# A graph transformer's residual stream kept with tokens on the partitions, and its layer norms done tile by tile

## The diff under test

The stream is kept as `x_rows` (125 tokens on the partitions x 10 tiles x 768). One new helper, `stage_rows`, does what a projection, its addition and the layer norms behind it did: for each tile of 125 tokens TensorE makes all 768 output features (two halves of 384 columns), VectorE adds them to the rows and takes mean and variance with bn_stats and bn_aggr, ScalarE takes the root, VectorE normalizes, TensorE turns the tile back, ScalarE copies it out. The steps of successive tiles overlap. The float32r split of the two last projections is gone: they are plain float32. Two norms have no projection ahead of them in their stage: the first reads the loaded rows, the second first turns the graph attention's output. The graph attention no longer adds to the stream. The graph convolution also gives rows, and sums its degrees on VectorE. The gate's logits and the store of the rows for the experts move into the last projection's stage.

```diff
@@ -122,7 +122,7 @@
                     sp.dma_start(edge_rows[:, n], e.rearrange("(r g e) -> r g e", g=EG, e=TT)).then_inc(loaded, 16)
                 sp.wait_ge(vec, 12)
                 sp.dma_start(loop_row[0:1, :], loop_i[:, :]).then_inc(ranged, 16)
-                sp.dma_start(g.ft[:, :, :, :].rearrange("p t k f -> p t (k f)"), x.rearrange("(t p) f -> p t f", p=TT)).then_inc(x_loaded, 16)
+                sp.dma_start(g.x_rows[:, :, :], x.rearrange("(t p) f -> p t f", p=TT)).then_inc(x_loaded, 16)
                 sp.wait_ge(x_loaded, 16)
...
     g.new_stage()
+    HALF = D // 2
+    two = z_rows is not None
+    norms = 2 if two else 1 if dst_T is not None or y_dram is not None else 0
...
+    LAG = norms + fold
     with ExitStack() as c:
-        x_rows = g.ft[:, :, :, :].rearrange("p t k f -> p t (k f)")
-        turned = g.sem("x_turned")
-        kept = g.sem("x_kept")
...
+                if linear is not None:
+                    w_of, b_of = linear["w"], linear["bias"]
...
+                    w_v = w_of.rearrange("(k f) m -> f k m", f=P)
+                    for k in range(kt):
+                        sp.dma_start(w_sb[:, k], w_v[:, k]).then_inc(w_loaded[k], 16)
+                    sp.dma_start(bias_wide[:, :], b_of.rearrange("(o m) -> o m", o=1).partition_broadcast(TT)).then_inc(bias_loaded, 16)
...
-                    if t >= 4:
-                        pe.wait_ge(kept, t - 3)
+                def sum_up(t):
+                    cols = slice(t * TT, (t + 1) * TT)
+                    if t >= 2:
+                        pe.wait_ge(raw_s if sigmoid else added, 2 * t - 2)
+                    if turn is not None:
+                        for k in range(KT):
+                            op = pe.transpose(ps[2 * (t % 2) + k // 3][0:TT, (k % 3) * P:(k % 3 + 1) * P], turn[:, k, cols], g.ident[:, :])
+                    else:
+                        for k in range(kt):
+                            if t == 0:
+                                pe.wait_ge(w_loaded[k], 16)
+                            for h, part in halves():
+                                op = pe.matmul(ps[2 * (t % 2) + h][0:TT, 0:HALF], linear["src"][:, k, cols], w_sb[:, k, part],
+                                               start=(k == 0), stop=(k == kt - 1))
+                    op.then_inc(summed, 1)
+
+                def turn_back(t):
+                    pe.wait_ge(flat_ready, t + 1)
+                    if t >= 2:
+                        pe.wait_ge(kept, t - 1)
+                        if gate is not None:
+                            pe.wait_ge(gate_kept, t - 1)
                     for k in range(KT):
-                        op = pe.transpose(ps[2 * (t % 4) + k // 3][:, (k % 3) * TT:(k % 3 + 1) * TT],
-                                          x_rows[:, t, k * P:(k + 1) * P], g.ident[0:TT, 0:TT])
+                        op = pe.transpose(ps[4 + 2 * (t % 2) + k // 3][:, (k % 3) * TT:(k % 3 + 1) * TT], flat[:, t % 3, k * P:(k + 1) * P],
+                                          g.ident[0:TT, 0:TT])
                     op.then_inc(turned, 1)
+
+                def gates(t):
+                    pe.wait_ge(kept, t + 1)
+                    for k in range(KT):
+                        op = pe.matmul(ps[5 + 2 * (t % 2)][0:wg.shape[2], 3 * TT:4 * TT], wg[:, k], y_tile[:, t % 2, k],
+                                       start=(k == 0), stop=(k == KT - 1))
+                    op.then_inc(gate_summed, 1)
+
+                if gate is not None:
+                    pe.wait_ge(gate_loaded, 16)
+                for s in range(NT + LAG + 1):
+                    if s < NT and source:
+                        sum_up(s)
+                    if norms and 0 <= s - LAG < NT:
+                        turn_back(s - LAG)
+                    if gate is not None and 0 <= s - LAG - 1 < NT:
+                        gates(s - LAG - 1)
+
...
+            @block.scalar
+            def _(act):
+                def bend(t):
+                    act.wait_ge(raw_s, 2 * t + 2)
+                    act.activation(raw[:, t % 2], raw[:, t % 2], ACT.Sigmoid, scale=2.0).then_inc(bent, 1)
+
+                def root(i, t):
+                    act.wait_ge(aggr[i], t + 1)
+                    act.activation(std[:, i, t:t + 1], mv[:, i, t, 1:2], ACT.Sqrt, bias=g.eps5[0:TT, 0:1]).then_inc(rooted[i], 1)
+
+                def keep(t):
+                    act.wait_ge(turned, t + 1)
+                    cols = slice(t * TT, (t + 1) * TT)
+                    if gate is not None and t >= 2:
+                        act.wait_ge(gate_summed, t - 1)
+                    for h in range(2):
+                        part = ps[4 + 2 * (t % 2) + h][:, 0:3 * TT].rearrange("p (k n) -> p k n", k=3)
+                        if gamma is not None:
+                            for k in range(3):
+                                op = act.activation(dst_T[:, 3 * h + k, cols], part[:, k], ACT.Identity,
+                                                    bias=gb[:, 1, 3 * h + k:3 * h + k + 1], scale=gb[:, 0, 3 * h + k:3 * h + k + 1])
+                        elif gate is not None:
+                            op = act.activation(y_tile[:, t % 2, 3 * h:3 * h + 3], part, ACT.Copy)
+                        else:
+                            op = act.activation(dst_T[:, 3 * h:3 * h + 3, cols], part, ACT.Copy)
+                    op.then_inc(kept, 1)
+
+                def keep_gates(t):
+                    act.wait_ge(gate_summed, t + 1)
+                    act.activation(logit[:, t * TT:(t + 1) * TT], ps[5 + 2 * (t % 2)][0:wg.shape[2], 3 * TT:4 * TT], ACT.Copy).then_inc(gate_kept, 1)
+
+                if gamma is not None:
+                    act.wait_ge(gb_loaded, 32)
+                for s in range(NT + LAG + 1 if norms else 0):
+                    if sigmoid and s < NT:
+                        bend(s)
+                    for i in range(norms):
+                        if 0 <= s - fold - i < NT:
+                            root(i, s - fold - i)
...
+                def before(t):
+                    if linear is not None and not sigmoid:
+                        dve.tensor_tensor(rows[:, t], rows[:, t], bias_wide[:, :], ALU.add).then_inc(biased, 1)
+
+                def add(t):
+                    dve.wait_ge(summed, t + 1)
+                    if sigmoid:
+                        if t >= 2:
+                            dve.wait_ge(added, 2 * t - 2)
+                        for h, part in halves():
+                            op = dve.tensor_tensor(raw[:, t % 2, part], ps[2 * (t % 2) + h][0:TT, 0:HALF], bias_wide[:, part], ALU.add)
+                            op.then_inc(raw_s, 1)
+                        return
+                    if linear is not None:
+                        dve.wait_ge(biased, t + 1)
+                    for h, part in halves():
+                        if times is not None:
+                            op = dve.scalar_tensor_tensor(out=rows[:, t, part], in0=ps[2 * (t % 2) + h][0:TT, 0:HALF], scalar=times,
+                                                          in1=rows[:, t, part], op0=ALU.mult, op1=ALU.add)
+                        else:
+                            op = dve.tensor_tensor(rows[:, t, part], rows[:, t, part], ps[2 * (t % 2) + h][0:TT, 0:HALF], ALU.add)
+                        op.then_inc(added, 1)
+
+                def fold_in(t):
+                    dve.wait_ge(bent, t + 1)
+                    for h, part in halves():
+                        dve.tensor_tensor(rows[:, t, part], rows[:, t, part], raw[:, t % 2, part], ALU.add).then_inc(added, 1)
+
+                def measure(i, t):
+                    of = rows if i == 0 else z_rows
+                    if i == 0 and (source or sigmoid):
+                        dve.wait_ge(added, 2 * t + 2)
+                    if i == 1:
+                        dve.wait_ge(normed[0], t + 1)
+                    for h, part in halves():
+                        dve.bn_stats(stats[:, i, t % 2, h], of[:, t, part]).then_inc(stats_s[i], 1)
+                    dve.wait_ge(stats_s[i], 2 * t + 2)
+                    dve.bn_aggr(mv[:, i, t], stats[:, i, t % 2]).then_inc(aggr[i], 1)
+
+                def normalize(i, t):
+                    of = rows if i == 0 else z_rows
+                    dve.wait_ge(rooted[i], t + 1)
+                    dve.reciprocal(rstd[:, i, t:t + 1], std[:, i, t:t + 1]).then_inc(inverted[i], 1)
+                    dve.wait_ge(inverted[i], t + 1)
+                    if i == norms - 1 and t >= 3:
+                        dve.wait_ge(turned, t - 2)
+                        if y_dram is not None:
+                            dve.wait_ge(y_stored[t % 3], 32 * (t // 3))
+                    to = flat[:, t % 3] if i == norms - 1 else z_rows[:, t]
+                    dve.tensor_scalar(to, of[:, t], mv[:, i, t, 0:1], rstd[:, i, t:t + 1], ALU.subtract, ALU.mult).then_inc(normed[i], 1)
+                    if gamma_rows is not None:
```

(206 more changed lines are left out.)

379 lines of the change are left out of this document (110 added, 269 removed).

## The computation

```python
def _layernorm(x, axis=-1, eps=1e-05):
    m = jnp.mean(x, axis=axis, keepdims=True)
    v = jnp.var(x, axis=axis, keepdims=True)
    return (x - m) / jnp.sqrt(v + eps)
...
    xn = _layernorm(x, axis=-1)
    x = x + _L0_gnn_ref(xn, ...) + _L0_mix_ref(xn[None], ...)[0]      # graph attention; linear attention, ends in out @ w_proj + b_proj
    x = x + _L0_ffn_ref(_layernorm(x, axis=-1)[None], ...)[0]         # one expert of 3, gelu(x @ W1 + b1) @ W2 + b2, times its score
    xn = _layernorm(x, axis=-1)
    x = x + _L1_gnn_ref(xn, ...) + _L1_mix_ref(xn[None], ...)[0]      # graph convolution; flow attention, ends in sigmoid(2.0 * (out @ W_proj + b_proj))
    x = x + _L1_ffn_ref(_layernorm(x, axis=-1)[None], ...)[0]
    return x
...
    def _L1_ffn_ref(x, ln1_g, ln1_b, ...):
        x = x + _attention(_layer_norm(x, ln1_g, ln1_b), qkv_w, qkv_b, proj_w, proj_b)
        xn = _layer_norm(x, ln2_g, ln2_b).reshape(B * N, C)
        moe_out = _moe_mlp(xn, gate_w, w1, b1, w2, b2).reshape(B, N, C)   # 2 experts of 8 for each token
        return x + moe_out
```

## Where the time went without the edit

| | |
|---|---|
| time, median of 3 | 3500.96 us |
| the profiled execution | 3497.98 us, span 3495.5 us, granted TensorE clock 0.936 of full |
| TensorE matmul busy | 2937.5 us, 84% of the span, 11318 instructions |
| VectorE busy | 1848.9 us, 53%, 2657 instructions |
| ScalarE busy | 832.4 us, 24%, 1364 instructions |
| DMA | 134.07 MB, mean 38 GB/s |

### One profiled run, no edit

How to read it: one execution, slowest core, us unless ns; L and a number is a source line. 1 busy time by engine, 2 the same in 40 slices (tenths; PEclk the granted TensorE clock), 3 DMA queues, 4 the chain that set the end, 5 groups by cost and what they waited for, 6 DMA issues and landing times. The chain is left out here.

```text
span 3495.5 us, 34988 instructions
## 1 busy us (share of the span) xinstructions
PE 2937.5 (84%) x11318; PEld 1937.3 (55%) x11319; DVE 1848.9 (53%) x2657; ACT 832.4 (24%) x1364; POOL 123.1 (4%) x126
## 2 busy tenths in 40 slices
PE   6888399985888859799999978699999999778996
PEld 4555276652343424455677765466666666655663
DVE  7786389951999940401165544446546545442113
ACT  1112111110555521110011112232232232232111
POOL 0000000000000000000000010100000000100113
PEclk9999699997999979899999979899999999888997
DMA  1000211102111100000101010000000000107225
GB/s 48 0 0 0 101 37 46 56 18 100 53 51 49 38 9 26 28 0 0 35 15 30 10 28 1 15 15 14 0 14 14 0 14 0 28 19 279 91 91 160
DMA packets 112440, 134.07 MB, mean 38 GB/s; under 512 B 23528, under 2 KB 93374, under 8 KB 112124
## 3 DMA queue, kind: packets, MB, share of 16 engines
q1 hardware_dynamic: 105733, 114.86, 10.0%
q0 software_dynamic: 6640, 18.32, 1.8%
HBM read 108.29 MB, written 24.79 MB: 38 GB/s over the span
## 5 line engine op out<-in xcount | busy, mean ns | idle before, releaser
L757 PE MATMUL bank<-gat_ring,ft_one 125*128 125x418 f32 x720 | 281.6, 530 | 74.5 <-DVE gat_ring L699 74.5
L1730 PE MATMUL bank<-att_prob,att_v 125*128 125x418 f32 x720 | 285.9, 513 | 2.7 <-ACT att_raw L1788 2.7
L1843 DVE TENSOR_REDUCE att_top<-bank 125x1 f32<-125x418 f32 x360 | 203.4, 588 | 143.8 <-PE bank L1702 139.2
L1795 ACT ACTIVATE att_prob<-bank 125x418 f32<-125x418 f32 x360 | 162.6, 520 | 419.0 <-PE bank L1720 418.7
L757 PEld LDWEIGHTS bank<-gat_ring,ft_one 125*128 125x128 f32 x720 | 130.1, 191 | 223.9 <-DVE gat_ring L699 115.2
L253 PE MATMUL bank<-y_T,hot_dst 125*125 x1125 | 215.3, 344 | 35.8 <-DVE y_T L201 32.7
L253 PEld LDWEIGHTS bank<-y_T,hot_dst 125*125 x1125 | 153.4, 137 | 96.7 <-issue 56.7
L900 DVE CUSTOM_DVE_ANT_0 masked<-a_wide,no_edge 125x1250 bf16<-125x1250 f32 x120 | 174.9, 1458 | 55.4 <-DMA a_wide<-a_rows_dram 36.5
L201 DVE TENSOR_SCALAR y_T<-node_ids,edge_cols 125x1250 f16 x375 | 202.6, 540 | 0.0
L662 ACT ACTIVATE gat_ring<-gat_ring,a_cols 125x1250 f32<-125x1250 f32 x120 | 159.4, 1335 | 137.6 <-DVE gat_ring L694 137.4
L1854 DVE RECIPROCAL att_inv<-att_raw 64x1250 f32<-64x1250 f32 x12 | 95.5, 7960 | 174.5 <-ACT att_raw L1788 174.5
(11 more groups left out here) (398 smaller groups left out, 4409.6 us busy)
## 6 DMA issues: line engine op xcount, KB each, us to landing
moe_w<-in_L_ffn_w_dram SPq DMA_DIRECT2D x16, 1152.0 KB, 12.1
moe_down_dram<-moe_slots SPq DMA_DIRECT2D x27, 384.0 KB, 2.3
a_wide<-a_rows_dram SPq DMA_DIRECT2D x12, 610.4 KB
u_wide<-uv_rows_dram SPq DMA_DIRECT2D x12, 610.4 KB
v_wide<-uv_rows_dram SPq DMA_DIRECT2D x12, 610.4 KB
counts_T<-in_L_mix_w_qkv_dram SPq DMA_DIRECT2D x18, 384.0 KB, 4.3
mix_w<-in_L_mix_W_qkv_dram SPq DMA_DIRECT2D x18, 384.0 KB, 3.5
att_w<-in_L_ffn_qkv_w_dram SPq DMA_DIRECT2D x18, 384.0 KB, 4.3
```

What stands on the lines that cost most here:

```text
L757: op = pe.matmul(ps[3 * h + n][:, 0:w], ft_one[:, h, j], ring[:, i % SLOTS, c0:c0 + w], start=(j == 0), stop=(j == NT - 1))
L1730: op = pe.matmul(ps[n][:, 0:wd], v[:, j, h:h + 2], prob[:, i % 2, c0:c0 + wd], start=(j == 0), stop=(j == NT - 1))
L1795: act.activation(prob[:, i % 2, c0:c0 + wd], ps[3 + n][0:TT, 0:wd], ACT.Exp, scale=0.125).then_inc(exped, 1)
L1843: dve.tensor_reduce(top[:, s % MC // NC, s % NC:s % NC + 1], ps[6 + s % 2][0:TT, 0:wd], AX_X, ALU.max).then_inc(reduced, 1)
```

## Expected

Stages closed by barriers each save what their slowest chain loses, the six norms of about 38 us being such chains; the stage terms sum to -134 us, giving 3367 us, range 3315 to 3415.

## Measured

The edit saved 4.9% of the run time.

The changed kernel takes 3332.01 us (median of 4, 3330.39 to 3333.86) against 3501.14 us of the kernel before: a ratio of 0.9514, 95% interval 0.9502 to 0.9526. The profiled execution took 3330.81 us, its span is 3329.1 us and the granted clock 0.933.

What follows compares the result with a forecast made beforehand.

Steps and rivals of the forecast that it cites:

- the graph attention: Graph attention stage, bound by VectorE: loses six additions of 1461 ns and 9.3 us of waits ahead of them, -14 us.
- the flow attention's projection: Flow attention's projection and its two norms: 169 us in all would become about 137 when fused, -32 us.
- the attention's projection: Softmax attention's projection and the last norm, now by rows: -8 us.
- The first norm: Load and first norm: 48 us become about 31, -17; a tile's norm 2.7 us with the root's round trip.
- The step of one tile: Flow attention's fused projection: some 7 us of VectorE plus up to 4 waiting on ScalarE's sigmoid and root table swaps.
- The normalizing pass: Norms by rows: VectorE passes taken near the 550 ns of a 384-wide pass over PSUM.
- the loss of the split: Unsplit projection by rows costs 79.8 us against 63.8 split, +16 us in each of two stages.
- the feed-forward part: Second feed-forward projection and its norm: 88 us become ten VectorE steps of 4.7 us and about 14 at the ends, -27.
- the graph convolution: Graph convolution: loses its degree matmuls and wide reciprocals ahead of the projection, -18 us.
- the experts' head: Start of the experts' stage: loses gate matmuls and the turning of rows, -20 us.
- the norm behind the graph attention: Norm stage after the graph attention: must turn its input and add it, +3 us.
- The strongest way to slower: Table swaps in all fifty fused steps and lower TensorE clock in two unsplit projections lose 290 us, near 3655; slower 0.03.

## Afterwards

### Why the forecast of a gain was right, and where its terms were off

The forecast was 3367 us, 134 us less than before; measured were 3332.01 us, 169 us less. The direction and the main mechanism, norms by rows and beside the matmuls, were right. Three terms were mis-sized: those of the graph attention, of the flow attention's projection and of the attention's projection. The first two gave 17 and 15 us more than forecast, the third 8 us less, so they partly cancel, and part of the first is a gain that was not forecast at all: that the total came within 35 us is in part luck.

**The main cause.** Six layer norms stood as stages of their own, 241 us together (37.9, 37.9, 39.6, 80.7 for two, 44.7), in which TensorE was busy for 159 us, VectorE for 156 and ScalarE for 89, partly one after the other. By rows a norm costs 2.4 us a tile, and behind a projection it lies beside the matmuls. With the norms of only the second feed-forward projection and the flow attention's projection moved back into stages of their own, still by rows, the kernel took 3375.98 us, 44 us more. In these two parts the row form of projection and norm is worth 30 us and the overlap 45 us, out of 75. The first norm with its loading gained 22.6 us; by rows it also no longer turns the input first, and no run separates the two. These three places make 98 us of the 166 us between the two spans.

**The graph attention was forecast at -14 us for its six lost additions and the waits ahead of them; it gave -30.8.** The additions took 8.8 us and the waits 9.3, which is 18 and not 14; scores and sums became only 9.5 us shorter (396.0 to 386.5 us), about the additions alone. The step that failed is one that the sum did not have: 21.4 us in which the kernel before waited at a barrier for a 6.1 MB refill of the edge counts. The new stage holds all its weights at once, so this transfer is issued right behind them, at the stage's start. With the refill alone issued late again the kernel took 3358.58 us, 26.6 us more, and a gap of 24.8 us was back. This gain has nothing to do with rows; the profile before showed it as VectorE waiting for a barrier whose queue waited 48.5 us for a transfer.

**The flow attention's projection and its norms were forecast to fall from 169 to 137 us; they fell from 156.0 to 108.6.** The 169 us were misread: the stage and its norms took 156.0, so the 32 us were booked from a start 13 us too high, and the forecast of what was left was 28 us too long. The step of one tile was taken as 7 us of VectorE and up to 4 us of waiting while ScalarE swaps tables, 11 us. It measured 8.75 us: 6.1 us of work and 2.7 us of wait, against 8.38 us of TensorE. The mechanism was right and its size was not: of a tile's two table loads only one lies in the wait. With the sigmoid left out, so that ScalarE swaps no tables, the wait fell to 1.28 us, TensorE's 8.38 us set the step, and the stage fell by only 5.0 us, to 103.6. The normalizing pass was one of the terms taken too high: near 550 ns for each half of 384, where the whole 125x768 took 680 ns. An addition of two such operands takes 952 to 959 ns. The Trainium skill, "VectorE: DVE Perf Modes", section "The perf-mode tier table", puts float32 tensor_scalar from SBUF a mode above tensor_tensor; the trace agrees in the order, with 1.4 times the rate.

On the swap itself the trace shows a load of 1.28 us and the root starting 1.30 us behind the load's start (2001.02 to 2002.32 us), 23 us for all 18. The Trainium skill, "ScalarE: Activation LUTs", section "What ACT_TABLE_LOAD costs", gives about 2.66 us for each switch, with a drain behind the load; by that the 18 would be an estimated 48 us. No drain shows here: without the swaps the wait for the root is 1.42 us shorter (2.70 to 1.28), and the measurement decides.

**The attention's projection and last norm were forecast at -8 us and gave +0.2.** The forecast left out the lead-in. TensorE waited ahead of its first tile for the gate's weights, and VectorE ahead of its own for two wide gain and shift vectors, all queued behind 2.3 MB of weights. With the wait for the gate's weights alone moved, the kernel took 3333.35 us, no change clear of the noise, as TensorE then stopped after two tiles for VectorE; with the wait for gain and shift moved as well, 3325.07 us, and the stage 110.9 us instead of 121.1, which is 10 us less than before the change and near the 8 that were forecast. So the loss of the split, 10 tiles of 7.75 us instead of six blocks of 10.29 us, 16 us more, was more than paid back by the overlap, and the lead-in took the rest. TensorE sets this stage's pace: 9.96 us a tile, of which 1.4 us are the gate's matmuls, moved here from the experts' stage.

The other terms held: the feed-forward part -27.5 us (forecast -27), the graph convolution -21.5 (-18), the experts' head -18.7 (-20), the norm behind the graph attention +0.3 (+3). In the feed-forward part the step was right too, 4.65 us of VectorE a tile where 4.7 was forecast; for the graph convolution and the experts only the stages' times bear the terms out. The first norm was taken as 2.7 us a tile and was 2.4.

The strongest way to slower had table swaps in all fifty fused steps and the lower clock in the two unsplit projections. Neither came: the stages without a sigmoid load one table each, and TensorE was granted 1.00 through both projections, once started (1975 to 2040 us and 2885 to 2980 us).

### What to carry to other kernels

A norm in its own stage is a chain in which engines wait for one another; put by rows behind the projection that feeds it, it costs what it adds to the longest engine's step of one tile, and its last tiles behind the last matmul (21 us for two norms with a sigmoid here). So add up that step for each engine, with the round trip to the root in it. Look at every barrier for a transfer that ends last: here one DMA issued earlier was worth 21 us, about an eighth of the gain. Let each engine wait for a load where it first uses it, not at the head of the stage: moving two such waits was worth 10 us of a 121 us stage here, and moving the first of them alone next to nothing.

### What the runs showed that was not expected

The degree sums on VectorE were slow: they read 12,500 values a partition at a stride of 1250, ten to a sum, and took 23.47 us, 1.88 ns a value. A sum over 7,500 values of which each partition reads neighbours took 7.97 us, 1.06 ns a value. The short sums are hardly the reason, as 640 neighbouring values, eight to a sum, took 0.82 us, 1.28 ns a value with all fixed cost in it; the stride is what is left, but no run changes it alone. The slow sum cost next to nothing, since TensorE projected tiles meanwhile and stopped for 1.1 us behind it.

TensorE's clock was not the same for a norm beside a projection and for one apart. In the two stages of norms taken apart, where TensorE waited between the tiles, it was granted 0.50 to 0.53 of full, its 1.2 GHz level, and six transposes took 1.51 us. Inside the fused stages, between matmuls that ran without a pause, it was granted 1.00 and the same six took 0.81 to 0.86 us; the last three of the flow attention's stage, behind its last matmul, took 1.51 us again. The lower clock did not set the single norm's pace: VectorE's 2.41 us a tile did, with TensorE waiting 0.90 us in each. Windows of the run with the norms taken apart (us from the start, then length, busy us of each engine, PEclk, DMA share, GB/s):

```profile
1303.70:1350.00 46.30, 40.40 (x120) 23.18 (x120) 21.32 (x33) 0.56 (x1) 0.00 (x0) 0.96 0.09 34
1350.00:1376.50 26.50, 15.13 (x60) 11.22 (x60) 19.37 (x50) 12.26 (x31) 0.00 (x0) 0.53 0.00 1
1970.00:2060.00 90.00, 80.67 (x240) 46.42 (x240) 21.92 (x44) 10.97 (x12) 0.00 (x0) 0.95 0.10 31
2060.00:2109.60 49.60, 15.12 (x60) 11.23 (x60) 38.16 (x97) 25.81 (x81) 0.00 (x0) 0.50 0.00 0
```

The projection's windows stand at 0.95 and 0.96, the norm's at half of full.
